# Cross-attention and a block feed-forward on one core: attention's batch loop written out, statistics of the next x spread over the steps

**Profile.** One profiled execution on the slowest core, in us unless ns is written; L12 is line 12 of the kernel. 1 busy time (PEld: TensorE's weight loads), 2 busy tenths in 40 slices (PEclk: granted clock), 3 DMA queues, 4 the chain that ended last, 5 costly groups with the idle time before them and its releaser, 6 DMA issues. The chain is left out here.

```text
span 3061.3 us, 75641 instructions
## 1 busy us (share of the span) xinstructions
PE 2664.2 (87%) x23812; PEld 1963.7 (64%) x23812; DVE 2249.6 (73%) x4099; ACT 1875.6 (61%) x3679; POOL 1407.7 (46%) x1055
## 2 busy tenths in 40 slices
PE   4999999999999999999999999974788888888654
PEld 3666666666666666666666666643677777777544
DVE  3877867778677786787867868762899999999521
ACT  3776766767667676676766767752556555555311
POOL 3444444444444444344443534425666766767200
PEclk9999999999999999999999999986999999999866
DMA  7131322313223133231332323113221212211399
GB/s 114 37 71 35 74 49 58 60 38 70 55 54 58 40 69 63 47 62 41 64 64 46 63 44 63 42 31 92 81 104 73 98 79 86 110 79 72 119 361 337
DMA packets 607469, 244.99 MB, mean 80 GB/s; under 512 B 448880, under 2 KB 597232, under 8 KB 599280
## 3 DMA queue, kind: packets, MB, share of 16 engines
q1 hardware_dynamic: 597104, 152.08, 24.1%
q0 software_dynamic: 4608, 58.72, 4.8%
q10 hardware_dynamic: 5376, 29.37, 2.5%
HBM read 151.99 MB, written 88.11 MB: 78 GB/s over the span
## 5 line engine op out<-in xcount | busy, mean ns | idle before, releaser
L622 DVE CUSTOM_DVE_ANT_0 neg_scores<-s_ps,mask_sb 128x750 f32<-128x750 f32 x896 | 811.1, 937 | 281.2 <-PE s_ps L430 277.0
L541 ACT ACTIVATE probs_t<-pt_ps 125x384 f32<-125x384 f32 x1344 | 608.4, 487 | 579.1 <-PE pt_ps L440 578.2
L469 PE MATMUL o_ps<-probs_t,values 125*64 125x512 f32 (+1 forms) x3072 | 698.3, 570 | 0.7 <-DVE probs_t L631 0.7
L440 PEld LDWEIGHTS pt_ps<-ident,probs_b 64*125 64x125 f32 x5376 | 339.8, 189 | 378.9 <-issue 378.9
L372 POOL TENSOR_TENSOR att<-att,row_inv 128x512 f32<-128x512 f32 (+1 forms) x128 | 123.9, 968 | 806.8 <-DVE row_inv L648 745.4
L984 ACT ACTIVATE hid<-up_ps 128x896 f32<-128x896 f32 x256 | 235.4, 920 | 360.8 <-PE up_ps L949 345.8
L440 PE MATMUL pt_ps<-ident,probs_b 64*125 64x64 f32 x5376 | 403.4, 282 | 58.4 <-issue 39.9
L1009 DVE TENSOR_TENSOR hid_lo<-hid,hid_hi 128x896 fp32r<-128x896 f32 x256 | 417.9, 1672 | 45.9 <-ACT hid_hi L990 45.1
L532 ACT ACTIVATE probs_a<-neg_scores,neg_max 128x750 f32<-128x750 f32 x448 | 413.3, 922 | 35.9 <-DVE neg_max L622 35.9
L532 ACT ACTIVATE probs_b<-neg_scores,neg_max 128x750 f32<-128x750 f32 x448 | 411.9, 919 | 29.2 <-DVE neg_max L622 27.4
L440 PE MATMUL pt_ps<-ident,probs_a 64*125 64x64 f32 x5376 | 370.4, 270 | 34.8 <-issue 25.6
(11 more groups left out here) (81 smaller groups left out, 4112.5 us busy)
## 6 DMA issues: line engine op xcount, KB each, us to landing
x_raw<-in_x_dram SPq DMA_DIRECT2D x256, 112.0 KB, 3.0
x1t_scratch<-x1t_sb SPq DMA_DIRECT2D x128, 224.0 KB, 3.1
z_in<-zt_scratch SPq DMA_DIRECT2D x28, 1024.0 KB, 16.8
out_dram<-z_out ACTq DMA_DIRECT2D x112, 256.0 KB, 6.2
values<-in_ctx_dram SPq DMA_DIRECT2D x64, 375.0 KB
keys<-in_ctx_dram SPq DMA_DIRECT2D x256, 92.0 KB
keys<-in_ctx_dram SPq DMA_DIRECT2D x256, 1.8 KB
w_raw<-in_L_ffn_up_dram SPq DMA_DIRECT2D x16, 256.0 KB, 2.7
```

The lines of the kernel that those rows point to most:

```text
L440: last = pe.transpose(pt_ps[pt_bank(gg, half)][0:TT, t * DH:(t + 1) * DH], src[rows, t * TT:(t + 1) * TT], ident[rows, rows])
L469: last = pe.matmul(o_ps[rows, 0:width], values[slot][:, t, rows], probs_t[c][gg][:, :, t, :], start=(t == 0), stop=(t == NT - 1))
L541: act.activation(probs_part(j, gg, half), turned_part(gg, half), ACT.Copy).then_inc(pt_act, 1)
L622: dve.tensor_tensor_reduce(out=neg_scores[gg][:, :], in0=s_ps[gg][:, 0:T], in1=mask_sb[:, j, :], scale=-1.0, scalar=3.0e38, op0=ALU.add, o ...
```

**Timings so far.**

- median of 3 runs: 3063.43 us
- the profiled execution: 3063.09 us, span 3061.3 us
- PE busy: 2664.2 us (87%), 23812 matmuls
- DVE busy: 2249.6 us (73%)
- ACT busy: 1875.6 us (61%)
- POOL busy: 1407.7 us (46%)
- instructions: 75641
- DMA queues that carry instructions (q8, q14): 3.39 MB and 1.43 MB

**Reference program.**

```python
xn = layernorm(x)
q = xn.reshape(b, s, 8, 4, 64); k = v = ctx.reshape(b, t, 8, 64)
scores = einsum('bsgrd,btgd->bgrst', q, k) / 8 + mask
out = einsum('bgrst,btgd->bsgrd', softmax(scores), v)
x = x + tanh(g_xattn) * out.reshape(b, s, 2048)
t = layernorm(x)[..., perm].reshape(b * s, 16, 128)
t = einsum('bhd,hdm->bhm', t, up)          # m = 512
t = einsum('bhm,hmd->bhd', gelu(t), down)
x = x + tanh(g_ffn) * t[..., unperm]
```

**Change tried.**

`all_periods` loses its loop: all 65 periods are written out, for each of the five engines, with numbers instead of registers in every wait and address. In period n = 2 VectorE takes the statistics of tile j of the next x in step j, instead of tiles 0 to 2, 3 to 4 and 5 to 6 in steps 1, 4 and 5; the sum of the means stays in step 6.

```diff
-        def all_periods(eng, period):
-
-            for u in range(NPAIR):
-                period(u, u)
-            with eng.Fori(1, B - 1) as b:
-                for n in range(NPAIR):
-                    period(b * NPAIR + n, n)
-            for n in range(NPAIR):
-                period(PAIRS - NPAIR + n, n)
-            period(PAIRS, 0)
+        def all_periods(period):
+
+            for u in range(PAIRS + 1):
+                period(u, u % NPAIR)
...
-            all_periods(pe, period)
+            all_periods(period)
...
                     if n == 2 and exists(u + 2, PAIRS):
-                        tiles = {1: (0, 1, 2), 4: (3, 4), 5: (5, 6)}.get(j)
-                        if tiles:
-                            take_stats(batch_of(u + 2), tiles)
+                        take_stats(batch_of(u + 2), (j,))
                         if j == NJ - 1:
                             sum_means(batch_of(u + 2))
```

More of the change, by code:

```diff
@@ L289, in period @@
                     load_values(u + 1, n + 1, 1 - slot)
-            all_periods(sp, period)
+            all_periods(period)
             store_pair(PAIRS - 1, NPAIR - 1)
@@ L407, in _ @@
             split_queries(0, 0)
-            all_periods(pool, period)
+            all_periods(period)
         @block.tensor
@@ L555, in period @@
                         exponentials(m, 1, probs_of(1, n, j), (slot * NJ + j) * 2 + 1)
-            all_periods(act, period)
+            all_periods(period)
         @block.vector
@@ L722, in _ @@
             dve.wait_ge(mask_in, 64)
-            all_periods(dve, period)
+            all_periods(period)
             dve.wait_ge(x1_stat, PAIRS)
```

**After the run.** Change in run time: -3.0%.

The kernel after takes 2968.69 us, the median of 4 runs (2964.59 to 2973.75); before took 3062.3 us beside it. The ratio is 0.9703, 95% interval 0.9675 to 0.9731: faster by 3.0%, some 94 us.

The account below looks back on a forecast made before the run. TensorE was taken to bound attention, the first two thirds of the span. Thirteen jumps back at 8.0 us make 104 us, the statistics count nothing: 3063.4 - 104 = 2959 us, range 2938 to 2985.

Parts of the forecast that it names:

- TensorE's jump back: Attention's batch loop: making all 65 periods straight-line code removes 13 jumps back, each costing 8.0 us.
- the stop: At a jump TensorE halts inside twelve transposes, no visible wait: 2.99 us before the second part, after 1.54 us before the first.
- 104 us for the jumps: Attention: thirteen jumps back at 8.0 us each go, the only gain counted.
- its rival: TensorE waits for its instructions, more often in long straight-line code: 26 stops instead of 13, 3167 us; slower given 0.03.
- undisturbed batch of 118.3 us: Attention loop batch without jump cost: 124.9 + 119.7 - 126.3 us, from the first, last and average loop batches.
- row sums of 0.64 us: Attention's matmuls, said to take 0.64 us in the first and last batch's straight-line code, 1.03 us behind a jump.
- the one batch taken for a stop without the half clock behind the jump before: First batch in attention's loop, 124.9 us: stop at its end, no low clock at its start.
- the straight periods at either end: Four straight-line periods at either end of attention show no stop, which speaks against the rival.
- The statistics: VectorE in attention: three operations of 1.87 us in one step become one per step; counted nothing, give or take 1 us per batch.

**Why the prediction was right in its direction and size, and which of its terms was off.**

The forecast was 2959 us with a range of 2938 to 2985 us; 2968.7 us was measured. The main cause of the gain is the one named: TensorE's jump back at the end of each batch of attention, 9.0 us each in the kernel before, 13 of them, 117 us. With TensorE's program alone written out the kernel took 2998.07 us (ratio to before 0.9857, interval 0.9798 to 0.9915); writing out the four other engines' programs alone left the stop as it was (3043 us, ratio 0.9987, interval 0.9953 to 1.002). With 6 jumps, in a loop whose body holds two batches, it was 2987.35 us (ratio 0.9816, 0.9757 to 0.9874), with a stop only where a jump was.

**How the terms add up.** By the starts of the row sums (16 short matmuls, once in every period), the 14 batches that were in the loop took 1760.4 us (160.41 to 1920.78) and take 1670.4 us now (164.35 to 1834.79), 90.0 us less. Without jumps they would have taken 14 x 117.35 = 1642.9 us in the loop's form (117.35 us is a batch without a jump in the loop of two batches), so the jumps were worth 117.5 us, and 27.5 us came back: 23 us because straight code is slower between the jumps, 4 us for the spread statistics. The prediction counted 104 us for the jumps and nothing for the other two. That it came within 10 us is partly luck: the jumps were counted 13 us too low, the 27 us in the other direction were missing, and the two misses offset each other in part.

**What stops TensorE.** The prediction gave no cause for the stop in its sum; its rival called it waiting for instructions. The trace bears that cause out. Queue q8 carries TensorE's instructions: its 207 transfers fell to 172 with TensorE's program alone written out and stayed 207 with only the others written out. At the jump near 403 us of the kernel before, queue q8 has one 16 KB transfer from 401.13 to 402.40 us; TensorE goes on at 404.28 us with 5 transposes, stops again, has the next transfer from 404.61 to 406.35 us, and goes on at 407.78 us. So two fetches one behind the other, each ending 1.4 to 1.9 us ahead of the work; the other twelve jumps show the same pair. (The profile puts the first stop, 1.54 us, down to ScalarE's exponentials, which the prediction passed over; but these had ended 0.7 us before TensorE went on, and where a batch ends inside the body of the loop of two batches the same transposes start with no idle time.) That the fetches hold TensorE is inferred from these times; no run changed the fetch alone. The Trainium skill ("Runtime: NRT & Kernel Launch", section "Instruction fetch mechanics") says that instructions come in 16 KiB blocks fetched ahead in sequence, and that a taken branch whose target isn't at hand forces a fetch before work can go on. The trace agrees: 16 KB a transfer, and the stop only at jumps.

**The price of a jump: 8.0 us predicted, 9.0 us measured.** The prediction subtracted batches of the loop that lacked one part or the other of the cost, which gave an undisturbed batch of 118.3 us. (It put the row sums of 0.64 us at 160.41 us down to straight-line code; they stand in the loop's first round, which no jump precedes.) The undisturbed batch inside the loop of two batches is 117.4 us. The difference comes from the one batch taken for a stop without the half clock behind the jump before: its last period, 37.26 us, was the longest of the thirteen, whose mean is 36.3 us. Stop and low clock were both in the term, and rightly. The two stops are 4.3 us a jump (1.42 and 2.88 us on average). The other 4.7 us, what is left of the price, come with the clock: after the second stop TensorE ran at 1.2 GHz instead of 2.4 (mean granted clock 0.50 from 407 to 416 us), and all matmuls of that stretch were slow, the row sums at 1.03 us instead of 0.64 us among them. In the loop of two batches the clock was 0.50 from 402 to 405 us and 0.99 from 405 to 415 us after the jump near 400 us, and that jump cost 5.9 us, of which 3.9 us were stops.

**The term that missed: straight-line code at the loop's pace.** The prediction took the removed jumps as the whole of it. Straight code has its own pace: with the statistics left where they were the batch takes 119.0 us, not 117.4 us, which is 23 us over 14 batches. This slower pace stood in the kernel before already: three straight periods of the last batch took 29.0 to 29.4 us, those of the loop 28.6 us. The prediction named the straight periods at either end as free of the stop and did not compare their length.

**Where the slower pace comes from.** It belongs to TensorE's program: 29.1 us with that alone written out, 28.5 us with all but that. In straight code TensorE's two wait instructions ahead of each group of transposes of the first head's probabilities stand with the later-ending wait first, so that another instruction is still to be gone through when VectorE's copy ends: the weights follow the copy by 0.23 us there, and by 0.12 us with the order put back. One semaphore increment that puts the order back made the kernel 2926.7 us, 42 us below the change, 37.6 us of it inside attention, with plain periods of 28.5 us. The 0.11 us in each of seven steps are enough for the 0.5 us of a period; the increment was the only way of putting the order back that was run.

**The statistics: nothing predicted, give or take 1 us a batch; they cost 0.3 us a batch.** With the loop kept and only the statistics spread, the period that holds them grew from 30.49 to 30.83 us; in straight code it is 31.22 us spread and 30.94 us as before. That is 4 to 5 us against the change. All of the gain is the unrolling's.

**The rival that did not come:** that endless straight code would meet the stop more often. After the change 172 transfers of 16 KB came on q8 instead of 207 (10.3 a batch of attention instead of 12.8), and from 130 to 2000 us the longest idle time of TensorE that nothing released was 0.2 us.

**What is not settled:** the start up to the first row sums took 68.2 to 75.3 us over the eight profiled kernels, whose programs do the same work there, and the part behind the last ones 1014 to 1024 us. In the two spans these came to +3.6 and -5.7 us; they are differences between executions as far as the traces tell. Nor is it settled why the half clock lasted less long after some jumps.

**What to carry to other kernels.**

- A loop's jump is priced by the engine that bounds the stage: look in its timeline at the jump for idle time without a releaser in the middle of a group, and for matmuls of double length behind it. Here the period with the stop was 6.6 us longer on average and the one behind it 2 to 3 us; the other engines' jumps, 2.3 us together, were hidden behind it. A longer loop body already takes most of it: with 6 jumps instead of 13 attention was 73 us shorter, and 90 us shorter with none.
- Writing a loop out also changes how waits are gathered into instructions. Compare the length of undisturbed periods in both forms, and let the wait that ends last stand in the last wait instruction ahead of the work: here that took a further 38 us off attention.

**What the runs showed of the hardware.**

- After a jump TensorE was stopped twice, 1.1 to 1.7 us and 2.0 to 3.7 us, each time until 1.2 to 2.0 us after a 16 KB instruction transfer had ended.
- Each such pair of stops was followed by a stretch at 1.2 GHz, of unequal length: after the jump near 403 us of the kernel before it still held at 416 us, after the one near 400 us of the loop of two batches it was over at 405 us. It cost about as much as the stops, 4.7 us of 9.0 us a jump.
- The order of two wait instructions on TensorE moved a period of seven steps from 29.0 to 28.5 us.
